# A node stage spread over eight steps, with the gate's weights stationary in four column blocks

## The diff under test

The stages of a tile are spread over eight steps instead of four: `up` lags two tiles, `n1` three, `turn_h` and `n2` four, `turn_x` five, `lift` six, the gate seven. The norm is split in an entering and a leaving half, with the second norm two tiles behind the first. The list at the end is gone: the steps go on for eight more.

The gate had the hidden tile (128x128) stationary and streamed the gate's 8 columns, in eight products. Now the gate's weights are stationary, padded with zeros to 32 columns, and the hidden tile's 128 columns are streamed; product m writes the 32 rows m % 4 of a 128x128 block of bank 5, so that four sums lie above each other. ScalarE copies the block to SBUF (`gathered`), and a product with four stacked 8x8 identities (`logits`) adds the four sums and turns the result.

```diff
+DEPTH = 8
-        wgs = sb("wgs", [L, HID // L, NE])
+        wgs = sb("wgs", [L, HID // L, L // 4])
+        fours = sb("fours", [L, NE])
+        g4 = sb("g4", [L, L])
...
+            for n_ in range(DEPTH // 2 * 2 + 2):
+                step(n_, n_ // 2, n_ % 2)
+            with loop(DEPTH // 2 + 1, (NT - 1) // 2) as i:
+                step(None, i, 0)
+                step(None, i, 1)
+            for n_ in range((NT - 1) // 2 * 2, NT + DEPTH):
+                step(n_, n_ // 2, n_ % 2)
...
 # ScalarE
+            def gathered(t, par):
+                act.wait_ge(s["g4_ps"], t + 1 + 1)
+                act.activation(g4[:, :], ps[5][:, D:D + L], ACT.Copy).then_inc(s["g4_sb"], 1)
...
-                stages(act, take_sums, (((1, squares(0)), (3, turned_x)), ((1, squares(1)), (2, turned_h)),
-                                        (), ((3, gelu(0)), (3, gelu(1)), (1, silu))),
...
+                stages(take_sums, (((2, squares(0), 0),), ((4, turned_h, 0), (7, gathered, 0), (6, gelu(0), 0)), ((2, squares(1), 0),),
+                                   ((3, silu, 0), (6, gelu(1), 0), (5, turned_x, 0))), act.Fori)
...
 # TensorE
             def turn_x(t, par, alone=0):
                 pe.wait_ge(s["xf_ready"], t + 1)
-                pe.wait_ge(s["th_sb"], t + 1 + 1)
+                pe.wait_ge(s["th_sb"], (min(t + 2, NT) if isinstance(t, int) else t + 2 - alone) + 1)
+                if not alone and not (isinstance(t, int) and t < 2):
+                    pe.wait_ge(s["g4_sb"], t)
                 turn(xf[par], 5).then_inc(s["tx_ps"], 1)
...
-            def gate(t, par, ahead=2):
-
+            def gate(t, par, alone=0):
                 pe.wait_ge(s["h_sb"], 2 * t + 2 + 2)
-                pe.wait_ge(s["n1_read"], (min(t + ahead, NT - 1) if isinstance(t, int) else t + ahead) + 1 + 1)
+                pe.wait_ge(s["tx_sb"], (min(t + 2, NT) if isinstance(t, int) else t + 2 - alone) + 2)
+                pe.wait_ge(s["th_sb"], (min(t + 4, NT) if isinstance(t, int) else t + 4 - 3 * alone) + 1)
+                pe.wait_ge(s["g4_sb"], t + 1)
+                for m in range(HID // L):
+                    g = m % 4 * (L // 4)
+                    done = nc.tensor.matmul(ps[5][g:g + L // 4, D:D + L], wgs[:, m, :], hh[:, m, :], start=(m < 4), stop=(m >= 4))
+                done.then_inc(s["g4_ps"], 1)
+
+            def logits(t, par, alone=0):
+                pe.wait_ge(s["g4_sb"], t + 1 + 1)
+                pe.wait_ge(s["y_read"], (min(t + 3, NT) if isinstance(t, int) else t + 3 - 2 * alone) + 1)
                 pe.wait_ge(s["g_read"], t + 3)
-                for m in range(HID // L):
-                    done = nc.tensor.matmul(ps[3][:, 0:NE], hh[:, m, :], wgs[:, m, :], start=(m == 0), stop=(m == HID // L - 1))
-                done.then_inc(s["g_ps"], 1)
+                nc.tensor.matmul(ps[4][:, D:D + NE], g4[:, :], fours[:, :], start=True, stop=True).then_inc(s["g_ps"], 1)
 
             def fused():
-                stages(pe, sums, (((1, up(0)), (3, turn_x), (4, gate)), ((1, up(1)), (2, turn_h)),
-                                  ((1, n1), (2, n2)), ((3, lift(0)), (3, lift(1)))),
...
+                stages(sums, (((2, up(0), 0),), ((3, n1, 0), (4, turn_h, 0), (7, gate, 0), (6, lift(0), 0)),
+                              ((2, up(1), 0), (4, n2, 0), (7, logits, 0)), ((6, lift(1), 0), (5, turn_x, 0))), pe.Fori)
...
 # VectorE
-                stages(dve, next_hot, (((1, pairx),), ((1, norms(0)), (4, take_g)), ((1, norms(1)),), ((1, norm),)),
...
+                stages(next_hot, (((1, pairx, 0),), ((2, norms(0), 0),), ((3, norm_in, 5),), ((3, norm_out, 2), (2, norms(1), 0))), dve.Fori)
```

More of the change, by code:

```diff
@@ L249, in gnn_moe @@
             nx_ready up_ps up_sb red_sb n1_ps n1_read ln_m ln_e ln_r ln_v hid_v sil_in sil_out th_ps th_sb y_ps y_read
-            xf_ready tx_ps tx_sb h_ps h_sb g_ps g_read
+            xf_ready tx_ps tx_sb h_ps h_sb g4_ps g4_sb g_ps g_read
             ex_in ex_out ohx_ready rk_ps tok_rdy moe_rdy tok_out
@@ L288, in buckets, with stages, step @@
                 body(b // RING, b % RING)
[L290 to L299, removed]
-                            run(2 * i + half - lag, (half - lag) % 2)
[L302 to L311, removed]
+        def stages(bucket, stage, loop):
+            def step(n_, i, half):
+                for q in range(4):
+                    if n_ is None or 4 * n_ + q < PAIRS:
+                        bucket(i, 4 * half + q)
+                    for lag, run, over in stage[q]:
+                        if n_ is None or 0 <= n_ - lag < NT + over:
+                            run(2 * i + half - lag, (half - lag) % 2)
+            for n_ in range(DEPTH // 2 * 2 + 2):
[5 more added lines that the diff above has]
+                step(n_, n_ // 2, n_ % 2)
         def choose(eng, fused, apart):
@@ L444, in _ @@
             gp.memset(ident[:, :], 0.0).then_inc(s["consts"], 1)
-            gp.wait_ge(s["consts"], 7)
+            gp.memset(wgs[:, :, :], 0.0).then_inc(s["consts"], 1)
+            gp.wait_ge(s["consts"], 8)
             gp.affine_select(out=ident[:, :], in_=ident[:, :], compare_op=ALU.not_equal, fill=1.0, base=0,
@@ L450, in _ @@
                              pattern=[[1, L]], channel_multiplier=-1).then_inc(s["consts"], 1)
-            gp.wait_ge(s["consts"], 9)
+            gp.wait_ge(s["consts"], 10)
             gp.wait_ge(s["zfill"], 16)
@@ L483, in general @@
                 roots(2 * NT)
-            choose(gp, lambda: roots(NT + 1), general)
+            choose(gp, lambda: roots(NT + 2), general)
             gp.wait_ge(s["zfill_m"], 16)
@@ L522, in _ @@
                      (wn2[:, :, :], w_n2.rearrange("(k p) c -> p k c", p=L)), (bn2[:, :], b_n2.unsqueeze(0).broadcast_to([L, D])),
-                     (wgs[:, :, :], wg.rearrange("(j p) e -> p j e", p=L)), (bgr[:, :], bg.unsqueeze(0).broadcast_to([L, NE]))]
+                     (wgs[:, :, 0:NE], wg.rearrange("(j p) e -> p j e", p=L)), (bgr[:, :], bg.unsqueeze(0).broadcast_to([L, NE]))]
             for h in range(2):
@@ L533, in _ @@
                           zeros.unsqueeze(1).broadcast_to([L, ZREPS, zcols])).then_inc(s["zfill"], 16)
-            for n_, k in (("agg_sb", 1), ("up_sb", 2), ("sil_out", 2), ("th_sb", 1), ("tx_sb", 1),
+            for n_, k in (("agg_sb", 1), ("up_sb", 2), ("sil_out", 2), ("th_sb", 1), ("tx_sb", 2), ("g4_sb", 1),
                           ("h_sb", 2), ("mt_sb", 2), ("mh_sb", 2)):
@@ L578, in _ @@
                 fields(0, par)
+            act.wait_ge(s["consts"], 10)
             for o, a in loads:
@@ L632, in run @@
                     act.wait_ge(s["h_ps"], 2 * t + h + 1)
-                    act.wait_ge(s["g_ps"], t + 1)
+                    act.wait_ge(s["g4_ps"], t + 1)
                     gelus(6 + h, hh, h * HALF).then_inc(s["h_sb"], 1)
@@ L648, in tile @@
                 def tile(t, par):
-                    for run in (squares(0), squares(1), silu, turned_h, turned_x, gelu(0), gelu(1)):
+                    for run in (squares(0), squares(1), silu, turned_h, turned_x, gelu(0), gelu(1), gathered):
                         run(t, par)
@@ L684, in _ @@
         def _(pe):
-            for n_, k in (("agg_ps", RING), ("up_ps", 4), ("n1_ps", 2), ("th_ps", 2), ("tx_ps", 2), ("g_ps", 1), ("my_ps", 2)):
+            for n_, k in (("agg_ps", RING), ("up_ps", 4), ("n1_ps", 2), ("th_ps", 2), ("tx_ps", 2), ("g4_ps", 1), ("my_ps", 2)):
                 pe.sem_inc(s[n_], k)
-            pe.wait_ge(s["consts"], 9)
+            pe.wait_ge(s["consts"], 10)
             def turn(src_, par):
@@ L806, in up, with n1 @@
                 return run
-            def n1(t, par, gates=3):
+            def n1(t, par):
                 pe.wait_ge(s["red_sb"], 2 * t + 2)
                 pe.wait_ge(s["n1_read"], t + 1)
-                pe.wait_ge(s["g_read"], t + 4 - gates)
                 for k in range(3):
@@ L816, in n1, with turn_h, n2 @@
                 done.then_inc(s["n1_ps"], 1)
-            def turn_h(t, par):
+            def turn_h(t, par, alone=0):
                 pe.wait_ge(s["sil_out"], t + 1 + 2)
-                pe.wait_ge(s["tx_sb"], t + 1)
+                pe.wait_ge(s["tx_sb"], t + 1 + alone)
                 turn(hs[par], 5).then_inc(s["th_ps"], 1)
-            def n2(t, par):
+            def n2(t, par, alone=0):
                 pe.wait_ge(s["th_sb"], t + 1 + 1)
                 pe.wait_ge(s["y_read"], t + 1)
+                if alone:
+                    pe.wait_ge(s["g_read"], t + 3)
                 for k in range(2):
@@ L837, in hidden, with turn_x @@
                 return done
-            def turn_x(t, par):
+            def turn_x(t, par, alone=0):
                 pe.wait_ge(s["xf_ready"], t + 1)
-                pe.wait_ge(s["th_sb"], t + 1 + 1)
+                pe.wait_ge(s["th_sb"], (min(t + 2, NT) if isinstance(t, int) else t + 2 - alone) + 1)
+                if not alone and not (isinstance(t, int) and t < 2):
```

(48 more changed lines are left out.)

## The program it belongs to

```python
_x   = layernorm(x) @ W_down + b_down                       # 3125 x 64
pair = _x[j] * rbf_r * factor_r                             # one row for each edge
agg0, agg1, aggh = segment sums of pair * (1, sph_v1, sph_v0) over i      # 1 + 3 + 5 planes of 64
node = concat(_x*agg0 @ W_up0 + b_up0, sum((_x*agg1 @ W_up1)**2), sum((_x*aggh @ W_uph)**2))
h    = silu(LN(node @ W_n1 + b_n1) * ln_g + ln_b)           # 3125 x 256
x    = x + h @ W_n2 + b_n2 + layernorm(x)
xf   = layernorm(x)
H    = gelu(xf @ W1 + b1)                                   # 3125 x 1024
probs = softmax(H @ Wg + bg); e = argmax(probs)             # the gate: 8 columns
out  = x + probs[e] * (H @ Wd[e] + bd[e])
```

## Baseline

| | |
|---|---|
| time, median of 3 | 1501.14 us (1497.85 to 1502.82) |
| profiled execution, own time | 1501.18 us |
| its span | 1499.4 us |
| TensorE products (PE), busy | 891.7 us, 59% |
| TensorE weight loads (PEld), busy | 759.0 us, 51% |
| VectorE (DVE), busy | 635.2 us, 42% |
| GpSimd (POOL), busy | 498.7 us, 33% |
| ScalarE (ACT), busy | 424.0 us, 28% |

### One profiled run, no edit

One profiled execution on the slowest core, in us unless ns is written; L12 is line 12 of the kernel. 1 busy time (PEld: TensorE's weight loads), 2 busy tenths in 40 slices (PEclk: granted clock), 3 DMA queues, 4 the chain that ended last, 5 costly groups with the idle time before them and its releaser, 6 DMA issues.

```text
span 1499.4 us, 22573 instructions
## 1 busy us (share of the span) xinstructions
PE 891.7 (59%) x6746; PEld 759.0 (51%) x6747; DVE 635.2 (42%) x1683; ACT 424.0 (28%) x982; POOL 498.7 (33%) x535
## 2 busy tenths in 40 slices
PE   1615222222223222107899999999999850999997
PEld 1614212222122221105677777777777750899986
DVE  7608445554445544406555455545555330111111
ACT  0122211222112221101344334424443420344431
POOL 0006777777777777750000000000000015111111
PEclk9997555555555555556777677767777765999999
DMA  9997233332333322593111111111110615111110
GB/s 334 300 266 236 92 111 119 118 110 91 109 119 119 111 90 79 113 178 104 44 43 49 42 41 40 46 42 43 39 46 6 225 41 190 35 53 51 52 49 26
DMA packets 112764, 149.97 MB, mean 100 GB/s; under 512 B 28498, under 2 KB 75304, under 8 KB 112470
## 3 DMA queue, kind: packets, MB, share of 16 engines
q1 hardware_dynamic: 65414, 88.38, 19.1%
q10 hardware_dynamic: 30608, 35.58, 9.3%
q0 software_dynamic: 16704, 25.54, 5.1%
HBM read 90.93 MB, written 59.15 MB: 100 GB/s over the span
## 4 chain that ended last, share of the span: by engine, by line
PE 41%; POOL 26%; issue 18%; DVE 8%; DMA 4%; POOLq 1%; ACT 1%; DVEq 1%; SPq 0%; ACTq 0%
POOL sorted_edges L459 25%; PE bank L835 8%; PE bank L927 6%; PE bank L803 6%; PE bank L791 5%; PE bank L814 4%; PE bank L857 4%; DMA pair_table_parts<-arena 3%; PE bank L691 2%; PE bank L828 2%; DVE work L1196 1%; POOL r L478 1%; PE bank L707 1%; POOLq L459 1%; POOL v L476 1%
## 5 line engine op out<-in xcount | busy, mean ns | idle before, releaser
L459 POOL DMA_INDIRECT sorted_edges<-work x416 | 415.7, 999 | 246.6 <-issue 246.6
L757 PE MATMUL bank<-arena 128*128 128x64 bf16 x1248 | 74.6, 239 | 332.9 <-DVE work L1117 148.5
L757 PEld LDWEIGHTS bank<-arena 128*128 128x128 bf16 x1248 | 69.0, 129 | 337.3 <-ACT arena L556 148.0
L835 PE MATMUL bank<-work,w_sb 128*128 128x128 f32 x1728 | 210.5, 282 | 4.7 <-ACT work L663 2.9
L835 PEld LDWEIGHTS bank<-work,w_sb 128*128 128x128 f32 x1728 | 205.8, 197 | 12.0 <-issue 6.8
L476 POOL TENSOR_SCALAR v<-mv 128x2 f32<-128x2 f32 x26 | 10.2, 394 | 509.5 <-DVE mv L1236 478.1
L791 PE MATMUL bank<-work,arena 128*64 128x144 f32 x1176 | 129.3, 373 | 54.0 <-DVE work L1181 51.7
L626 ACT ACTIVATE work<-bank,b1c 128x128 f32<-128x128 f32 x432 | 118.9, 379 | 139.0 <-PE bank L835 138.9
L791 PEld LDWEIGHTS bank<-work,arena 128*64 128x64 f32 x1176 | 94.5, 178 | 76.0 <-issue 72.4
L803 PE MATMUL bank<-work,wup 64*128 64x64 f32 (+2 forms) x300 | 96.5, 474 | 38.2 <-DVE work L1196 37.0
L1181 DVE TENSOR_TENSOR work<-arena 128x864 f32<-128x864 f32 x98 | 103.7, 1058 | 33.6 <-PE bank L791 28.2
(11 more groups left out here) (172 smaller groups left out, 1279.6 us busy)
## 6 DMA issues: line engine op xcount, KB each, us to landing
arena<-in_dst_row SPq DMA_DIRECT2D x52, 512.0 KB, 5.6
sorted_edges<-arena ACTq DMA_DIRECT2D x1, 21756.0 KB, 82.5
arena<-sorted_edges SPq DMA_DIRECT2D x98, 222.0 KB, 2.5
arena<-in_edge_attr SPq DMA_DIRECT2D x26, 512.0 KB
sorted_tokens<-zeros_m ACTq DMA_DIRECT2D x1, 8481.0 KB, 52.0
arena<-in_L_ffn_Wd SPq DMA_DIRECT2D x8, 1024.0 KB, 11.9
work<-sorted_tokens SPq DMA_DIRECT2D x29, 257.0 KB, 2.6
sorted_edges<-work POOLq DMA_INDIRECT x416
```

The costliest lines, as they stand in the source:

```text
L459: gp.indirect_dma_start(out=srt[:, :], out_offset=bass.IndirectOffsetOnAxis(ap=posi[par][:, c:c + 1], axis=0), in_=rec[par][:, c, :], in_o ...
L757: done = nc.tensor.matmul(ps[5 + n % 2][:, t * P:(t + 1) * P], pick[n][:, t, :], xwin[n][:, j, :], start=(j == 0), stop=(j == 2))
L835: done = nc.tensor.matmul(out_[:, m * L:(m + 1) * L], w1_sb[:, k, (lo + m) * L:(lo + m + 1) * L], a[:, k, :], start=(k == 0), stop=(k == 1))
```

## Measured

New time over old: 0.8947, so faster.

The changed kernel takes 1343.28 us (median of 4, 1339.21 to 1345.48) against 1501.47 us before: a ratio of 0.8947, with a 95% interval of 0.8917 to 0.8976, or 158 us less. The profiled execution has a span of 1343.6 us.

A forecast was written before the change was run, and what follows sets the result against it. TensorE was taken to bound the node stage, about half the time at 1.2 GHz. 24 x (1.2 + 1.3 - 0.8 + 1.7) = 82 us, less about 12 for run-out, gave 70 us saved: 1431 us, within 1390 to 1480.

The forecast's parts named there:

- Less idling: Node stage, TensorE idle while `up` waits for VectorE's pair product: a larger lag removes this, 1.2 us a step.
- a shorter gate: Gate in each step: four column blocks 0.95 us plus last product 0.25 us, 1.3 us less than the 2.5 before.
- more clock: Node stage, TensorE: less idling and mixed thin and dense work return 1.7 of 11 us a step at half speed.
- new wait: Ahead of the gate: it waits for the turned h's copy, 0.4 us and as much for hand-overs, 0.8 us.
- The longer run-out: End of the node stage: eight steps of run-out instead of four cost about 12 us.
- The way to a slower kernel: Gate blocks one after another at half clock (3.8 us), copy stalls each step, longer run-out: 1515 us; chance of slower 0.12.

## Looking back

### Why the prediction was wrong in size

The kernel was forecast faster, by 70 us to 1431 us with a range of 1390 to 1480, and became faster by 158 us. Less idling, a shorter gate and more clock, the three savings that it named, all came. The term that failed is the clock: priced at 41 us, it gave back some 95 us. The prediction put that term on less idling and on mixing thin work with dense; that the gate's old form itself lowered the clock, it did not name.

**The main cause: TensorE is granted 2.4 GHz through nearly the whole node stage.** The mean granted clock of the stage went from 0.74 to 0.97 (1.00 from 750 to 1000 us). Sums, `up`, `n1` and the turns, the same products in the same number, take 225 us instead of 320: 95 us of the 158. The prediction gave the clock 1.7 us a step, 41 us over 24 steps, as if "a part" of the half-speed time came back. Nearly all of it came back: a sum at half clock took 1.64 us and takes 0.89 now, the second `up` 2.43 and now 1.28, `n1` 2.86 and now 1.49. The trace of before showed sums, `up` and `n1` at both clocks already, and pricing the two slow sums, the second `up`, `n1` and a turn at full clock would have given over 4 us instead of 1.7.

**Why the clock had been low.** Two things each brought it down, and the change takes both away. One is idle time of TensorE ahead of `up`: with that alone taken out of the old kernel, by forming the pair product before the norm, it took 0.9598 of the time (1444.18 us) and its mean clock from 750 to 1050 us rose from 0.74 to 0.81; with an idle time of 1.9 us a step put into the changed kernel, its clock there fell from a mean of 0.99 to 0.87 and it took 87 us longer by the ratios, 45.6 us of them that waiting itself. The other is the gate's old form. With the new gate alone the old kernel took 0.9539 of the time, at a mean clock of 0.86. In the old kernel without the idle time, half speed was granted in every other step just as the 8-column products ended, with TensorE busy all through, and in the steps between 0.9 us later, behind a wait of 0.19 us; and with the old gate put back alone, the changed kernel took 1409.28 us, some 60 us more, of which the gate itself is less than half (1.3 us of 2.8 us a step), and the rest is the lift that then runs at half clock. Neither brings a fall in each step: waits of 1.8 and 1.9 us, and some of the old gates, also passed at full clock. What decides it is open, and so is whether the few columns of the old gate count or its longer time. The Trainium skill, page "TensorE: Matmul & The Clock Gate", section "A second HAM failure mode: psum-queue depth-cycling", describes a kernel that idles briefly between groups of matmuls and has its clock swing between two levels. The run with the idle time put in agrees, by a mean clock of 0.87 in place of 0.99.

**Why the deep lags count beside that.** With the new gate and without the idle time, but with the old lags, the kernel took 0.9325 of the time and not 0.8947. TensorE, faster now, waited for VectorE elsewhere: 30 us of 300, with waits of up to 1.4 us, and the clock fell behind such waits (mean 0.90). In the changed kernel no wait of TensorE for VectorE shows between 750 and 1050 us. Whether the lags or the norm cut in two halves does more for this was not tried apart.

**The gate, forecast at 1.3 us less a step,** came to 43 us over 25 tiles, 1.7 us each. The step of thought was right: column blocks run at once. Of the 1.7 us the form alone is worth about 1.2 at full clock (1.95 us for the old gate put back into the changed kernel, against 0.65 for the new one and 0.12 for the last product); the rest came with the clock, by estimate. That this meets the forecast is partly luck, since the forecast set a new gate at half clock against an old one at both clocks. At half clock the new gate takes 1.08 us (near 1042 us) where 0.95 was estimated: the blocks gain somewhat less than four times. The gate's 16 records of 128 columns would take 1.99 us one after another, at the 0.97 ns a column of `n1` (1.49 us for 6 records of 256), and took 0.65 us, 3.1 times faster. The Trainium skill, page "TensorE: Matmul & The Clock Gate", Part 3 "Packing small matmuls — row/col tiling", has three column tiles run at once 2.38 times as fast. The trace agrees in kind, with 3.1 times for four. The last product cost 0.12 us in the chain instead of the estimated 0.25.

**Idle time against new wait, forecast at 1.2 less 0.8 us a step,** came out so: the wait for the pair product (37 us in the stage, about 1.5 us in each of 24 steps) went, and the gate's wait for the copy of the turned h came, 0.67 us in each of 22. All in all TensorE's time without work fell by 14 us.

**The longer run-out, forecast at 12 us,** was 15 us: from the last sum's end to the last gate result it takes 67.8 us (997.8 to 1065.6) and took 52.4 (1169.6 to 1222.0). The sums themselves, from first to last, take 318 us instead of 492.

**The way to a slower kernel,** four blocks one after another at half clock with a stall for the copy in each step, did not happen: the blocks overlapped, and with the stall of 0.67 us in each step the clock stayed full. Its 1515 us is not added up in the prediction; with the prediction's own terms, no clock given back, it is 1501 + 24 x (3.8 + 0.25 - 2.5 + 0.8 - 1.2) + 12 = 1541 us.

### What to carry to other kernels

Where TensorE is the limit and its granted clock swings within a step, first price the step at full clock, product by product, from the same trace: that is what is to be had, and it can be more than all idle time. Then look at what TensorE did before each fall, and expect more than one culprit; here taking either one away gave 4 to 5%, both 7%, and the whole, with the other engines made early enough for the faster TensorE, 10.5%. These figures hold the idle time and the gate's own time that were saved as well as the clock. A product with few streamed columns behind full 128x128 weights is worth trying the other way round, with the narrow operand stationary in column blocks that run at once; here that took a gate from 1.95 to 0.65 us at full clock.

### What the runs showed of the hardware that was not expected

Half speed was granted without any idle time for 17 us before: in the old kernel with its idle time taken out, TensorE was busy throughout, sixteen records of 8 columns against 128x128 weights (two for each of the gate's eight products) ran for 1.85 us, and the clock went from 1.00 to 0.50 as they ended. How long it then stayed down went with what followed: about 3.4 us in the changed kernel with the old gate put back, where half of the lift, products of 128 columns, came next, and about 7 or 10 us by turns in the old kernel without its idle time, where sums, `up` and turns came next and `n1` only later. That what followed is the reason was not shown.
